# Shared expert in plain fp32, routed weights rounded during the last heads, last router chain placed first

**Profile.** How to read it: one execution, slowest core, us unless ns; L and a number is a source line. 1 busy time by engine, 2 the same in 40 slices (tenths; PEclk the granted TensorE clock), 3 DMA queues, 4 the chain that set the end, 5 groups by cost and what they waited for, 6 DMA issues and landing times.

```text
span 687.6 us, 9694 instructions
## 1 busy us (share of the span) xinstructions
PE 572.1 (83%) x2740; PEld 439.5 (64%) x2746; DVE 503.4 (73%) x1101; ACT 361.6 (53%) x806; POOL 425.8 (62%) x416
## 2 busy tenths in 40 slices
PE   5788679675886789989989899899999876779992
PEld 3443335433444568867777678788878756769991
DVE  4698989879996577868988878976687544844436
ACT  2997975584442663468435486445443533414430
POOL 1097879595685866867769777688768403703440
PEclk9999999998998899999999999999999997879997
DMA  9794011000010000000000000330002100034125
GB/s 321 296 331 157 0 61 62 0 0 0 1 31 1 1 1 1 1 0 1 1 1 24 9 1 0 110 126 9 1 1 89 49 1 1 31 109 124 55 70 184
DMA packets 12924, 38.95 MB, mean 57 GB/s; under 512 B 2720, under 2 KB 9248, under 8 KB 11016
## 3 DMA queue, kind: packets, MB, share of 16 engines
q1 hardware_dynamic: 11000, 33.21, 14.4%
q0 software_dynamic: 1872, 5.12, 2.2%
HBM read 32.15 MB, written 15.51 MB: 69 GB/s over the span
## 4 chain that ended last, share of the span: by engine, by line
PE 39%; DVE 19%; issue 6%; ACT 4%; POOL 3%; DVEq 0%; ACTq 0%; POOLq 0%
PE ps L488 13%; PE ps L706 5%; PE ps L731 5%; PE ps L742 4%; DVE hs L1475 3%; PE ps L858 3%; PE ps L694 2%; PE ps L718 2%; DVE rr L1447 2%; ACT work L1077 1%; DVE x L1671 1%; DVE stage L1467 1%; DVE work L1491 1%; PE ps L825 1%; DVE stage L1469 1%
## 5 line engine op out<-in xcount | busy, mean ns | idle before, releaser
L1077 ACT ACTIVATE work<-ps,hs,rq 128x256 f32<-128x256 f32 x128 | 71.1, 559 | 113.9 <-DVE hs L1480 113.8
L1708 POOL TENSOR_TENSOR work<-work,bcz 128x512 f32<-128x512 f32 x64 | 82.4, 1297 | 20.5 <-DVE work L1306 20.4
L561 PE MATMUL ps<-work,nwin 128*128 128x512 f32 x128 | 71.1, 639 | 12.8 <-DVE stage L1312 7.1
L1753 POOL TENSOR_TENSOR work<-work 128x512 f32<-128x512 f32 x60 | 62.3, 1039 | 27.8 <-ACT work L1070 27.4
L1773 POOL TENSOR_TENSOR work<-work,hs 128x512 f32<-128x512 f32 x64 | 66.6, 1041 | 19.0 <-DVE hs L1485 19.0
L742 PE MATMUL ps<-G,work 128*128 128x256 f32 x256 | 68.6, 392 | 8.3 <-DVE work L1491 8.2
L1475 DVE TENSOR_REDUCE hs<-ps 128x2 f32<-128x512 f32 x64 | 44.0, 688 | 42.6 <-PE ps L706 42.5
L731 PE MATMUL ps<-work,ctxn 128*128 128x256 f32 x256 | 68.1, 389 | 0.0
L706 PE MATMUL ps<-stage 128*128 128x256 f32 x256 | 66.6, 383 | 0.4 <-DVE work L1306 0.4
L1070 ACT COPY work<-ps 128x512 f32<-128x512 f32 x64 | 37.7, 589 | 55.7 <-PE ps L488 55.7
L488 PE MATMUL ps<-rA,xT 128*128 128x512 f32 x192 | 56.3, 430 | 7.2 <-DVE x L1405 3.2
(11 more groups left out here) (279 smaller groups left out, 1436.3 us busy)
## 6 DMA issues: line engine op xcount, KB each, us to landing
slots<-in_fill SPq DMA_DIRECT2D x8, 1028.0 KB, 18.8
eraw<-in_gu SPq DMA_DIRECT2D x1, 2816.0 KB
stage<-in_w SPq DMA_DIRECT2D x2, 1024.0 KB, 9.2
G<-in_Wo SPq DMA_DIRECT2D x1, 2048.0 KB, 12.1
eraw<-by_slot SPq DMA_DIRECT2D x2, 1024.0 KB, 6.7
G<-slots SPq DMA_DIRECT2D x13, 128.5 KB, 2.0
work<-slots SPq DMA_DIRECT2D x10, 128.5 KB, 2.1
sraw<-in_sh SPq DMA_DIRECT2D x1, 1088.0 KB
```

The source lines that it names most:

```text
L561: pe.matmul(ps[:, Y_BANK, :], nwin[:, P - CH - CH * jj:2 * P - CH - CH * jj], hC[n % HC], start=(jj == 0), stop=(jj == JT - 1)).then_inc(s ...
L1077: act.activation(Pb[n % 4][:, qt, :], ps[:, n % 2, qt * S:qt * S + S], ACT.Exp, bias=hs[:, n % 4, 2 + qt:3 + qt], scale=rq[:, (n // GRP) % ...
L1708: pool.tensor_tensor(hC[n % HC], hb[n % HB], Cs[hf], ALU.mult).then_inc(s["hc_done"], 1)
L1753: pool.tensor_tensor(psq[p % 2], praw[p % 4], praw[p % 4], ALU.mult).then_inc(s["psq_done"], 1)
```

**Old kernel.**

| | us |
|---|---|
| median of 3 runs | 692.9 (690.52 to 693.46) |
| profiled execution | 689.37 |
| its span on the core | 687.6 |
| TensorE matmul busy | 572.1 (83%) |
| VectorE busy | 503.4 (73%) |
| GpSimd busy | 425.8 (62%) |
| ScalarE busy | 361.6 (53%) |

**Computes.**

```
logits = x @ gate_weight.T                        # 8 experts
topk_w, topk_idx = top_k(softmax(logits), 2)      # then normalised
g = silu(x @ w_gate[e].T) * (x @ w_up[e].T)       # F = 176, routed
y = sum over the two experts of topk_w * (g @ w_down[e].T)
y = y + (silu(x @ sw_gate.T) * (x @ sw_up.T)) @ sw_down.T   # FS = 352, shared
x = x + tanh(g_ffn[1]) * y
```

**Patch.** The shared expert multiplies the fp32 tokens, weights and hidden values directly; the rounding of tokens, shared weights and hidden values into high and low parts goes. The eleven chunks of routed weights are rounded during the last heads: all high parts on ScalarE, eight of the low parts on GpSimd, three later. The planned times of the last router chain and of the shared steps are new, and a table load for the exponential is placed ahead of it by hand.

```diff
-WCHUNKS = 14
+WCHUNKS = 11
+EARLY_LOW = 8
...
-    "z_stat": 0.1, "z_xn": 0.3, "z_T": 0.5, "z_route": 0.7, "z_pick": 1.5, "z_mask": 1.6, "z_rank": 1.9, "z_pos": 2.0, "z_blocks": 2.05,
-    "z_weight": 3.6, "z_scatter": 2.6, "x_split3": 1.75,
-
-    "s_gu": -0.3, "s_T": 0.85, "s_down": 1.6,
+    "z_stat": 0.15, "z_xn": 0.3, "z_T": 2.0, "z_table": 2.4, "z_route": 3.0, "z_pick": 3.5, "z_mask": 3.6, "z_rank": 4.8, "z_pos": 5.0, "z_blocks": 5.8,
+    "z_weight": 7.4, "z_scatter": 5.5,
...
+SHARED = {
+    "s_gate": [-1.45, -0.5, 1.0, 2.5, 6.4, 6.7],
+    "s_up": [-1.4, -0.45, 1.1, 3.2, 6.5, 6.8],
+    "s_T": [0.2, 0.3, 5.3, 5.6, 7.3, 7.5],
+    "s_down": [0.6, 0.9, 5.9, 6.2, 7.8, 8.1],
+}
...
-    for j in range(3):
-        yield END - 4.5 + 0.8 * j, "w_split", j
-    for j in range(3, WCHUNKS):
-        yield END + 0.3 + 0.3 * (j - 3), "w_split", j
-    for b in range(B - 1):
-        yield END - 7.2 + 0.9 * b, "x_split", b
-    yield END + AT["x_split3"], "x_split", B - 1
...
+    yield END + AT["z_table"], "z_table", 0
+    for j in range(WCHUNKS):
+        yield END - 4.1 + 0.25 * j, "w_split", j
+        yield (END - 4.0 + 0.25 * j if j < EARLY_LOW else END + 0.6 + 0.1 * j), "w_low", j
+    for name, times in SHARED.items():
+        for i, t in enumerate(times):
+            yield END + t, name, i
...
-                for z, name in enumerate(("s_gate", "s_up")):
-                    f_ = slice(FS * z, FS * z + FS)
-                    three(pe, ps[:, bank + z, 0:FS], [(xmH[:, k, t_], xmL[:, k, t_], shGH[k][:, f_], shGL[k][:, f_]) for k in range(2)]
-                          ).then_inc(s[name], 1)
+            def shared_in(i, z, signal):
+                for k in range(2):
+                    last = pe.matmul(ps[:, 2 * (i % 2) + z, 0:FS], xmf[:, k, i * P:i * P + P], shG[k][:, FS * z:FS * z + FS],
+                                     start=(k == 0), stop=(k == 1))
+                last.then_inc(s[signal], 1)
...
-                three(pe, ps[:, 6, 0:DM], [(shH[i % 2][0:n, c * P:c * P + P], shL[i % 2][0:n, c * P:c * P + P], shDH[0:n, c, :], shDL[0:n, c, :])
-                                           for c, (c0, n) in enumerate(FSC)]).then_inc(s["down_done"], 1)
+                for c, (c0, n) in enumerate(FSC):
+                    last = pe.matmul(ps[:, 6, 0:DM], shT[i % 2][0:n, c * P:c * P + P], shD[0:n, c, :], start=(c == 0), stop=(c == len(FSC) - 1))
+                last.then_inc(s["down_done"], 1)
...
+            def z_table(_):
+                act.preload_act_table_set("natural_log_exp_and_others")
...
-            def s_lo(i):
-                n = FSC[2][1]
-                dve.wait_ge(s["hid_hi"], 2 * i + 2)
...
+            def w_low(j):
+                c_ = weight_chunk[j]
                 pool.wait_ge(s["wsplit"], j + 1)
+                pool.tensor_tensor(elow[:, c_], eraw[:, c_], rA[:, c_].bitcast(F32), ALU.subtract).then_inc(s["wsplitL"], 1)
```

More of the change, by code:

```diff
@@ L188, in plan @@
     yield END + AT["z_blocks"], "z_blocks", 0
-    for j in range(3):
-        yield END - 4.5 + 0.8 * j, "w_split", j
-    for j in range(3, WCHUNKS):
-        yield END + 0.3 + 0.3 * (j - 3), "w_split", j
-    for b in range(B - 1):
-        yield END - 7.2 + 0.9 * b, "x_split", b
-    yield END + AT["x_split3"], "x_split", B - 1
[L196 to L199, removed]
+    yield END + AT["z_table"], "z_table", 0
[5 more added lines that the diff above has]
+            yield END + t, name, i
 AFTER = {
     "act": {"piece": 0.13, "scores": 0.4, "probs_T": 0.5, "f_up": 0.22, "f_stat": -0.28, "G": 0.69, "a_lnT": 0.35, "m_route": -0.17, "z_route": 0.3,
-            "x_split": 0.06, "w_split": 0.25, "s_gu": 0.3, "s_T": 0.1},
+            "s_gate": 0.35, "s_T": 0.1},
     "dve": {"piece": 0.65, "head_max": 0.2, "scores": 0.715, "piece_T": 0.13, "values": 0.39, "project_out": 0.08, "f_xqT": 0.1,
-            "f_hT": 0.16, "f_down": 0.32, "a_lnT": 0, "m_T": 0.23, "m_route": 0.38, "z_T": 0.23, "z_route": 0.2, "x_split": 0.2,
-            "s_gu": 0.45, "s_T": 0.25, "s_down": 0.4},
-    "pool": {"f_norm": 0.02, "piece": 0.19, "scores": 1.24, "f_peak": 0.12, "f_stat": -0.05, "a_stat": 0.14, "m_stat": 0.58, "m_xn": 0.5, "z_stat": 0.1, "z_xn": 0.2, "w_split": 0.1},
+            "f_hT": 0.16, "f_down": 0.32, "a_lnT": 0, "m_T": 0.23, "m_route": 0.38, "z_T": 0.23, "z_route": 0.2,
+            "s_up": 0.45, "s_down": 0.4},
+    "pool": {"f_norm": 0.02, "piece": 0.19, "scores": 1.24, "f_peak": 0.12, "f_stat": -0.05, "a_stat": 0.14, "m_stat": 0.58, "m_xn": 0.5, "z_stat": 0.1, "z_xn": 0.2},
 }
@@ L300, in build @@
         eraw, _, sraw = shared_space(("eraw", [P, 8192], F32), ("gap", [P, 15360], F32), ("sraw", [P, 5152], F32))
-        elow, workr, stager, slow = shared_space(("elow", [P, 8192], F32R), ("workr", [P, 9216], F32R), ("stager", [P, 6144], F32R),
-                                                 ("slow", [P, 5152], F32R))
+        elow, _, stager, _ = shared_space(("elow", [P, 8192], F32R), ("gap2", [P, 9216], F32), ("stager", [P, 6144], F32R), ("gap3", [P, 5152], F32))
         cwb = cstage[:, 0:TAPS * DI].rearrange("p (j e) -> p j e", j=TAPS)
@@ L359, in build @@
         xn = [a.rearrange("p (i c) -> p i c", i=2) for a in [stage[:, 4096:4608]] + [work[:, 7424:7936]] * 3]
-        xmH = stager[:, 2048:4096].rearrange("p (k t) -> p k t", k=2)
-        xmL = stager[:, 4096:6144].rearrange("p (k t) -> p k t", k=2)
         GUH, GUL = [a.rearrange("p (k e f) -> p k e f", k=2, e=E) for a in (rA[:, 0:5632], elow[:, 0:5632])]
         DN = [a.rearrange("p (e c) -> p e c", e=E) for a in (eraw[0:F2, 5632:7680], sraw[0:F2, 0:2048])]
[L365 to L376, removed]
+        shG = [sraw[:, 2048 + 704 * k:2752 + 704 * k] for k in range(2)]
+        shD = sraw[:, 3456:4224].rearrange("p (c o) -> p c o", c=3)
+        weight_chunk = [slice(512 * j, 512 * j + 512) for j in range(WCHUNKS)]
         sg = [work[:, 512 * i:512 * i + FS] for i in range(2)]
@@ L380, in build @@
         yb = [work[:, 2048 + 256 * i:2304 + 256 * i] for i in range(NYB)]
-        shH = [workr[:, 3072 + 768 * i:3456 + 768 * i] for i in range(2)]
-        shL = [workr[:, 3456 + 768 * i:3840 + 768 * i] for i in range(2)]
+        shT = [work[:, 3072 + 384 * i:3456 + 384 * i] for i in range(2)]
         xrows = [work[:, 5120 + ROW * i:5120 + ROW * i + ROW] for i in range(10)] + [
@@ L411, in build @@
                      "mln mpow mxn mxT_done mxT_evac rl_done rneg rexp masked rank_done place_done xms_copy scattered blocks_ready "
-                     "xmh xml wsplit wsplitL shared_lo s_gate s_up silu_done mul_done hidT_done hid_hi hid_lo down_done down_evac "
+                     "wsplit wsplitL s_gate s_up silu_done mul_done hidT_done hid_lo down_done down_evac "
                      "b_xT b_xH b_xL b_gu out_done "
@@ L773, in m_rank, with s_gate @@
                 last.then_inc(s["rank_done"], 1)
[L776 to L780, removed]
+            def shared_in(i, z, signal):
[3 more added lines that the diff above has]
+                last.then_inc(s[signal], 1)
+            def s_gate(i):
+                pe.wait_ge(s["mxT_evac"], i // 2 + 1)
                 if i == 0:
-                    pe.wait_ge(s["wsplit"], 3)
-                    pe.wait_ge(s["shared_lo"], 3)
+                    pe.wait_ge(s["ld_shared"], 32)
                     pe.wait_ge(s["exps"], 2 * 16 * B)
@@ L790, in s_gu, with s_up @@
                     pe.wait_ge(s["b_xL"], BLOCKS)
-                for z, name in enumerate(("s_gate", "s_up")):
-                    f_ = slice(FS * z, FS * z + FS)
-                    three(pe, ps[:, bank + z, 0:FS], [(xmH[:, k, t_], xmL[:, k, t_], shGH[k][:, f_], shGL[k][:, f_]) for k in range(2)]
-                          ).then_inc(s[name], 1)
+                shared_in(i, 0, "s_gate")
+            def s_up(i):
+                shared_in(i, 1, "s_up")
             def s_T(i):
@@ L863, in _ @@
                         f_xqT=f_xqT, f_up=f_up, f_hT=f_hT, f_down=f_down, G=value_out, a_lnT=a_lnT, m_T=m_T, m_route=m_route,
-                        m_rank=m_rank, z_T=m_T, z_route=m_route, z_rank=m_rank, s_gu=s_gu, s_T=s_T, s_down=s_down)
+                        m_rank=m_rank, z_T=m_T, z_route=m_route, z_rank=m_rank, s_gate=s_gate, s_up=s_up, s_T=s_T, s_down=s_down)
             in_order("pe", mine)
@@ L869, in _ @@
             pe.wait_ge(s["wsplit"], WCHUNKS)
-            pe.wait_ge(s["wsplitL"], WCHUNKS - 3)
+            pe.wait_ge(s["wsplitL"], WCHUNKS)
             for k in range(-2, BLOCKS + 1):
@@ L880, in _ @@
                     b_down(k - 1)
-            for name in ("s_gu", "s_T", "s_down"):
-                for i in range(AHEAD, NT):
-                    mine[name](i)
+            for i in range(AHEAD, NT):
+                s_gate(i)
+                s_up(i)
+            for i in range(AHEAD, NT):
+                s_T(i)
+            for i in range(AHEAD, NT):
+                s_down(i)
         @block.scalar
@@ L1091, in m_route @@
```

(36 more changed lines are left out.)

**Outcome.** New time over old: 0.984, so faster.

The changed kernel took 681.01 us (median of 4 runs, 680.67 to 683.40) beside 693.18 us for the kernel before (690.52 to 693.59): ratio 0.984, 95% interval 0.9806 to 0.9874. It is 12.2 us faster, three times the forecast 4 us and outside the forecast range.

The account below looks back on a forecast made before the run. TensorE was to bound the stretch from last head to first block once the router chain shortened. First transpose 4 us earlier, ScalarE copies perhaps costing 1, tail even, fuller clock 1 to 2: about 4 us in sum, 688.5 us, range 683 to 694.

Parts of the forecast that it names:

- The last heads: Before the heads' end: two dearer fp32 shared tiles add 1 us, and ScalarE copies may cost 1 us.
- The router and shared stage: Last head to first block's transpose: TensorE sets the end, and the transpose comes near 606, 4 us earlier than 610.12.
- some 7 us less idling and slow clock: TensorE before the first block: busy 11.02 of 16 us at clock 0.68, so gaps can close, some 7 us less.
- 2 us for dearer products: Four shared tiles after the heads: plain fp32 products cost about 2.4 us a tile against 1.92, adding 2 us.
- The four mask operations: Last router chain: about 1.2 us each beside GpSimd's roundings, 0.19 once quiet; early rounding takes some 4 us off.
- The forecast's start of the scatters: End of the router chain: scatters start near 589 instead of 594.39, with 2 us off from their own rounding wait.
- the new order give back 3 us: Router chain: two shared outputs and a third shared input go ahead of the router's transpose, giving back about 3 us.
- The blocks: Start of the block loop: a fuller clock may give 1 to 2 us.
- The tail: After the blocks: two dearer shared tiles and two missing subtractions cancel.
- The slower case: TensorE at low clock throughout: first transpose 2 us later, heads lose 2, about 697 us; chance of slower 0.13.

**Why the prediction was wrong.**

The kernel got 12.2 us faster, 693.18 to 681.01, and the main cause is that rounding work left the places where the engines' fixed orders pass through the critical path. The larger part is the shared roundings that plain fp32 makes needless: with the shared expert in plain fp32 and nothing else changed the kernel took 683.62 us, 0.9888 of the kernel before (interval 0.9832 to 0.9944). The rest is the routed roundings moved into the last heads: with them moved as well, and the order of steps left as it was, it took 679.26 us, 0.9798 of it (0.9739 to 0.9857). The stages below are read from one profile of each kernel.

**The last heads: forecast 2 us slower (1 for two dearer shared tiles, 1 for ScalarE's copies), measured 5.3 us faster.** This is the step that failed, and its 7.3 us are most of the 8 by which the forecast missed. The forecast priced what the change adds to the heads and put at nothing the six shared roundings that it takes out of them. Three of the six sit at 541 to 551 us in the kernel before, ahead of the 555 us from which the change was taken to act. VectorE was busy 7.7 and ScalarE 10.2 of the 16 us from 540 on, so both had room, and the six cost time all the same. VectorE's subtraction stood in its order ahead of the copy that TensorE needed and waited for ScalarE (0.82 us of waiting, 0.84 us of work), and TensorE then idled 1.82 us at one head and 0.93 at the next. With the shared expert in plain fp32 and nothing else changed, the heads went from 68.0 to 62.0 us; with the six roundings put back unused into the changed kernel, from 62.7 to 68.9. ScalarE's six copies alone cost 0.7 us and six subtractions that wait for nothing cost 1.4, so the wait across engines is most of it. What the forecast had feared is real but small: early rounding costs the heads 0.7 us (62.0 to 62.7). The median of the kernel with the six put back rose by 2.9 us only, to 683.95.

**The router and shared stage: forecast about 5 us shorter from the heads' end to the first block (some 7 us less idling and slow clock, less 2 us for dearer products), measured 4.8.** The size was right, its account only in part. The four mask operations did shrink from about 1.2 to 0.2 us each. Behind the masks TensorE did set the end: over the whole stage it was busy 27.5 us before and after, and idled 4.8 us less. The forecast's start of the scatters, near 589, doesn't follow from its own amounts (594.39 less 4 and 2, plus 3, is 591.4); they came 17.6 us after the router's statistics instead of 23.7, and did not set the first block. The forecast also overlooked a second stall of VectorE, in the kernel before; its GpSimd, VectorE and TensorE timeline:

```profile
599.30 3.76 POOL L1799 TENSOR_TENSOR elow<-eraw,rA 128x512 fp32r<-128x512 f32 x3
...
599.61 3.48 DVE L1568 TENSOR_TENSOR xp<-xp 128x2 f32<-128x2 f32 x1
...
604.57 0.55 PE L805 MATMUL ps<-ident,work 128*128 128x128 f32 x3 [2.11 <-DVE work L1614]
```

The same VectorE operation in the changed kernel:

```profile
598.42 0.15 DVE L1559 TENSOR_TENSOR xp<-xp 128x2 f32<-128x2 f32 x1
```

One VectorE operation on 128 x 2 values took 3.48 us, until GpSimd had done three roundings; in the changed kernel it takes 0.15. Behind it waited the sixth shared tile's multiply and the fifth tile's low-part subtractions, and TensorE idled 2.11 us for the multiply. The Trainium skill, SBUF — State Buffer, section "Who interferes with whom", says that a VectorE instruction with two SBUF inputs contends with a GpSimd instruction that reads SBUF, and that issue order decides who blocks. The trace agrees that they contend, at 3.48 us against 0.15. On the order the measurement decides: the second and third roundings started after the VectorE operation, at about 600.6 and 601.8, and still ended before it.

How the gain splits between the masks and this stall is not shown. TensorE waited 3.08 us for the masks in the kernel before and 3.06 in the changed one; with early rounding in the old order it waited for neither the masks nor the stall.

The forecast also let the new order give back 3 us in the router chain and be part of the account. At the exponential it gave back 2.1 (10.9 us after the statistics, 8.8 with the old order and early rounding), but the first block hardly moved. The order turned out to be worth nothing once the rounding was early: with the old order and early rounding the same stretch took 34.3 us and the kernel 679.26 us, with the new order 34.7 and 681.01. With late rounding the new order made it worse, 687.31 us against 683.62, as the exponential stood behind ScalarE's roundings and behind shared work on TensorE.

**The blocks: forecast 1 to 2 us from a fuller clock, measured 2.8.** The clock was fuller, as forecast; whether the change made it so isn't shown. The first 6 us of the block loop, kernel before and then changed kernel, in the busy time by windows (the figure after the five engines is the granted clock):

```profile
610.00:616.00 6.00, 5.18 (x18) 4.65 (x19) 1.94 (x5) 1.43 (x4) 0.00 (x0) 0.50 0.46 122
```

```profile
603.50:609.50 6.00, 5.05 (x33) 4.66 (x34) 2.61 (x8) 2.25 (x7) 0.00 (x0) 1.00 0.47 126
```

At 0.50, the lower level (1.2 GHz), TensorE got through 18 matmul records where at 1.00 it got through 33. Before, it had idled 2.1 us up to 604.6 behind the stalled VectorE operation, and its products were slow from 607.5 on; after, that stall is gone. That this gap brings the slow spell on isn't shown. The kernel with the six roundings put back has no such stall and was at 0.52 in its first 6 us as well, with blocks of 56.3 us; the kernel with plain fp32 alone has the stall (3.14 us) and was at 1.00, with blocks of 53.8. So this part of the gain may be luck of the profiled run.

**The tail: forecast even, measured 0.7 us longer**, as two shared tiles take 4.75 us there instead of 3.85 and the missing subtractions return only little.

**The slower case, fp32 at the lower clock throughout,** did not come: the granted clock between heads and blocks rose from 0.75 to 0.85.

**What to carry to other kernels.**

Count what a change takes out of a stage as carefully as what it adds. A small step that waits for another engine costs everything that stands behind it in its own engine's fixed order, whatever the busy shares say: here 0.7 and 1.4 us of work, apart, became 6.2 together in the heads. Where GpSimd streams from SBUF, look for tiny VectorE operations with times that fit GpSimd's and not their own size; here moving the stream helped, and a new order around it added nothing.

**What the runs showed of the hardware that was not expected.**

A single 128 x 2 VectorE operation waited out three GpSimd roundings in a row (599.61 to 603.09, the roundings ending at 603.06), although each of four mask operations had slipped in behind one rounding (1.2 us each). With plain fp32 alone it took 3.14 us and ended with three roundings as well.

A hand-made table load was lost: a silu between it and the exponential made ScalarE load twice more, three loads of 1.28 us back to back but for one silu of 0.46 us. The Trainium skill, ScalarE: Activation LUTs, section "What ACT_TABLE_LOAD costs", gives about 1.28 us for the load and about 2.66 us for the whole switch with a drain; the load agrees, but here the next activation started 1.30 us after the load did (576.72 to 578.02), so the measurement decides for 1.3 us.

Identical code ahead of the twelfth-last head reached it between 502.7 and 509.1 us. A difference of a few us in the span of two profiles is not yet an effect; some stages counted from a common event agreed to a few tenths (tail 21.6 us in all seven kernels after the change, blocks 53.8 in six of them), but not all: the stage between heads and blocks took 32.0 to 34.7 us in four kernels with the same code there, the shorter the higher the granted clock (0.95 to 0.85).
